# Cross attention: one weight per batch, W1 + diag(t) W4, for two of the four projected parts, and earlier loads at both ends of the stage

**Profiler page.** The page is one execution under the profiler, slowest core; times in us unless marked ns, Lnnn a source line. Parts: engine busy times, 40 slices in busy tenths (PEclk is TensorE's granted clock), DMA queues, the critical chain, the costliest instruction groups (busy, mean ns, idle before and its releaser), DMA issues. The chain is left out here.

```text
span 1611.0 us, 25885 instructions
## 1 busy us (share of the span) xinstructions
PE 1471.7 (91%) x7290; PEld 1194.2 (74%) x7290; DVE 1100.3 (68%) x1723; ACT 919.1 (57%) x1590; POOL 472.8 (29%) x402
## 2 busy tenths in 40 slices
PE   4799999999999999679999999999679999999885
PEld 3677777777877778458788878778558878787664
DVE  5788888888888888265636726635457777777896
ACT  5677767777766777236217226235146666666764
POOL 0111111111111112210040040130436666667644
PEclk9899999999999999879999999999979999999998
DMA  7766666666667666251111112013339999999987
GB/s 248 240 224 231 227 224 228 223 227 229 233 225 228 225 223 214 81 175 44 40 53 47 45 40 78 26 40 110 128 117 284 258 265 267 263 272 267 269 289 218
DMA packets 102773, 294.94 MB, mean 183 GB/s; under 512 B 18498, under 2 KB 36931, under 8 KB 95554
## 3 DMA queue, kind: packets, MB, share of 16 engines
q1 hardware_dynamic: 82722, 256.24, 47.3%
q0 software_dynamic: 20000, 38.10, 11.4%
HBM read 255.94 MB, written 34.41 MB: 180 GB/s over the span
## 5 line engine op out<-in xcount | busy, mean ns | idle before, releaser
L507 DVE TENSOR_TENSOR xa_ctx_lo<-xa_raw,xa_ctx_hi 128x1024 fp32r<-128x1024 f32 x256 | 338.5, 1348 | 63.2 <-ACT xa_ctx_hi L359 62.6
L359 ACT ACTIVATE xa_ctx_hi<-xa_raw 128x1024 fp32r<-128x1024 f32 x256 | 265.6, 1059 | 142.1 <-DMA xa_raw<-ctx_cols 68.3
L2103 DVE TENSOR_TENSOR ex_w_lo<-w_raw,ex_w_hi 128x1024 fp32r<-128x1024 f32 (+1 forms) x96 | 169.6, 1774 | 60.9 <-ACT ex_w_hi L1988 60.1
L1933 POOL DMA_INDIRECT out<-ex_y,shared_near_pair x64 | 136.7, 2136 | 105.0 <-DMA out<-ex_y,shared_near_pair 54.9
L1988 ACT ACTIVATE ex_w_hi<-w_raw 128x1024 fp32r<-128x1024 f32 (+1 forms) x96 | 142.0, 1494 | 25.1 <-PEq L820 24.0
L82 PE MATMUL ex_up<-ex_w_hi,ex_xT_hi 128*128 128x512 f32 x320 | 134.3, 420 | 11.3 <-DVE ex_w_lo L2103 8.2
L309 POOL TENSOR_TENSOR xa_var_eps<-xa_mean_var,xa_eps_pow 128x1 f32<-128x1 f32 x16 | 3.1, 192 | 473.9 <-DVE xa_mean_var L526 473.9
L84 PE MATMUL ex_up<-ex_w_hi,ex_xT_lo 128*128 128x512 f32 x320 | 126.9, 397 | 0.0
L83 PE MATMUL ex_up<-ex_w_lo,ex_xT_hi 128*128 128x512 f32 x320 | 126.0, 394 | 0.0
L82 PE MATMUL xa_scores<-xa_ctx_hi,xa_cw_hi 128*128 128x512 f32 x256 | 103.2, 403 | 6.2 <-DVE xa_cw_lo L507 6.2
L82 PE MATMUL xa_summed<-xa_ctx_hi,xa_probsT_hi 128*128 128x512 f32 x256 | 106.7, 417 | 0.3
(11 more groups left out here) (317 smaller groups left out, 3806.3 us busy)
## 6 DMA issues: line engine op xcount, KB each, us to landing
w_raw<-W_expert SPq DMA_DIRECT2D x50, 1536.0 KB, 9.4
xa_raw<-ctx_cols SPq DMA_DIRECT2D x128, 512.0 KB, 4.6
xa_raw<-ctx_rows SPq DMA_DIRECT2D x128, 512.0 KB, 4.4
out<-sa_acc SPq DMA_DIRECT2D x18, 256.0 KB, 2.0
xa_x_in<-x SPq DMA_DIRECT2D x16, 256.0 KB, 5.8
xa_raw<-W_lT SPq DMA_DIRECT2D x8, 512.0 KB, 4.6
x_rows<-xa_x SPq DMA_DIRECT2D x16, 256.0 KB, 4.9
normed_rows<-sa_xn_second SPq DMA_DIRECT2D x16, 256.0 KB, 2.0
```

The lines of the kernel that those rows point to most:

```text
L359: return nc.scalar.activation(out, src, ACT.Copy)
L507: return V.tensor_tensor(out, raw, hi.bitcast(F32), ALU.subtract)
L1933: pool.indirect_dma_start(out, bass.IndirectOffsetOnAxis(ap=pairs, axis=0), y[:, u, :], None, compute_op=ALU.add).then_inc(added, 16)
L2103: return V.tensor_tensor(out, raw, hi.bitcast(F32), ALU.subtract)
```

**Timings so far.**

| Engine | busy us in the span | share | instructions |
|---|---|---|---|
| TensorE, matmul | 1471.7 | 91% | 7290 |
| TensorE, weight load | 1194.2 | 74% | 7290 |
| VectorE | 1100.3 | 68% | 1723 |
| ScalarE | 919.1 | 57% | 1590 |
| GpSimd | 472.8 | 29% | 402 |

**Reference program.**

```python
def xattn(c, q, w_cq, b_cq, w_c, b_c, w_q, b_q, W_l, b_l):   # c: 16x128x512, q: 16x2048x512
    cq = einsum('bcd,bqd,d->bcq', c, q, w_cq) + b_cq
    s = (c @ w_c + b_c)[:, :, None] + (q @ w_q + b_q)[:, None, :] + cq
    a = softmax(s, axis=2)
    c2q_att = einsum('bcq,bqd->bcd', a, q)
    b_att = softmax(max(s, axis=2), axis=1)
    q2c_att = einsum('bc,bcd->bd', b_att, c)[:, None, :]
    x = concatenate([c, c2q_att, c * c2q_att, c * q2c_att], axis=-1)
    return x @ W_l.T + b_l                                    # W_l: 512 x 2048

x = x + xattn(layernorm(x), ctx, ...)
x = x + self_attention(layernorm(x))
x = x + experts(layernorm(x))
```

**Modification.** Two of the parts, c W1 and (c * t) W4, become one product with a weight made for each batch on VectorE, `fold`, which is split into high and low like the others. W1 and W4 stay as loaded; the other two parts of the weight are split as before. The folded product of batch b is made in step b + 1, after the first transposes of its probabilities, and the residual add moves behind it. The first batch gets lists of its own. The weight no longer passes through the context's raw buffers: it is loaded in four parts to a place of its own, between the rows of the first batch and the columns of the second. The small inputs are loaded from ScalarE's queue. In the last step, the first two pieces of the second stage's weight and its first four batches of x are loaded, and the layernorm moments of those are taken, ahead of the end of the first stage.

```diff
 # memory
-        wl_hi = m.sb("wl_hi", [P, KZ, D], F32R)
+        with nc.sbuf_tensor("xa_wl_raw", [P, KZ, D], F32) as wl_raw:
+            pass
         wl_lo = m.sb("wl_lo", [P, KZ, D], F32R)
...
+        wl_hi = m.sb("wl_hi", [P, 2 * KD, D], F32R)
+        with nc.sbuf_tensor("xa_fold", [P, KD, D], F32) as fold:
+            pass
+        fold_lo = m.sb("fold_lo", [P, KD, D], F32R)
+        fold_hi = m.sb("fold_hi", [P, KD, D], F32R)
...
 # block.sync
-            for u in range(NU):
+            def load_weights(part):
+                sp.dma_start(wl_raw[:, part * KD:(part + 1) * KD, :], W_lT[:, part * KD:(part + 1) * KD, :]).then_inc(weight_landed[part], 16)
+
+            for u in range(RAW):
                 load_cols(0, u)
-            for w in range(KZ // NJ):
-                if w < RAW:
-                    sp.wait_ge(lo_done.sem, lo_done.value(0, NU - RAW + w + 1))
-                else:
-                    sp.wait_ge(weight_lo, w - RAW + 1)
-                sp.dma_start(raw[:, w % RAW, :].rearrange("p (j d) -> p j d", j=NJ),
-                             W_lT[:, w * NJ:(w + 1) * NJ, :]).then_inc(weight_landed[w % RAW], 16)
-            for h in range(NU):
-                if h < RAW:
-                    sp.wait_ge(weight_lo, KZ // NJ - RAW + h + 1)
-                load_rows(0, h)
+            sp.dma_start(x_in[:, 1, :], x[1]).then_inc(x_landed[1], 16)
+            sp.dma_start(b_l_rows[:], b_l[None, :].to_broadcast([P, D])).then_inc(const_landed, 16)
+            for u in range(RAW, NU):
+                load_cols(0, u)
+            for h in range(RAW):
+                load_rows(0, h)
+            load_weights(1)
+            load_rows(0, 4)
+            load_rows(0, 5)
+            load_weights(2)
+            load_rows(0, 6)
+            load_rows(0, 7)
+            load_weights(0)
             load_cols(1, 0)
             load_cols(1, 1)
+            load_weights(3)
             load_cols(1, 2)
             load_cols(1, 3)
...
             step(B - 2, 0, 1)
+            sp.wait_ge(lo_done.sem, lo_done.value(B - 1, 2 * NU))
+            sp.nop(nofuse=True)
+            for n in range(2):
+                sp.dma_start(shared.xg[:, n * G:(n + 1) * G, :].rearrange("p r d -> p (r d)"),
+                             W_qkT[:, n * KH:(n + 1) * KH, :].rearrange("p k n -> p (k n)")).then_inc(shared.w_landed[n], 16)
+            sp.wait_ge(probs_turned.sem, probs_turned.value(B - 1, QC))
+            sp.wait_ge(x1_stored.sem, x1_stored.value(G - 1, 16))
+            sp.nop(nofuse=True)
+            sp.dma_start(shared.x_group[:], x1_out[0:G].rearrange("b p d -> p b d")).then_inc(shared.group_landed.sem, 16)
             step(B - 1, 1, 0)
...
 # block.gpsimd, a step
                 hold(b)
                 x_plus_bias(b, r, i)
-                token_part_low(b)
-                if more:
-                    normed_low(b + 1)
+                normed_low(b)
...
 # block.scalar
+            def fold_high(b, half):
+                act.wait_ge(folded.sem, folded.value(b, NJ * half + NJ))
                 act.wait_ge(z_done.sem, z_done.value(b, 0))
-                high(cq2c_hi[:], cq2c[:]).then_inc(cq2c_hi_done.sem, 1)
+                ks = slice(half * NJ, half * NJ + NJ)
+                high(fold_hi[:, ks, :].rearrange("p k d -> p (k d)"), fold[:, ks, :].rearrange("p k d -> p (k d)")).then_inc(fold_hi_done.sem, 1)
...
                 probsT_high(b, 2)
-                token_part(b)
-                token_part_high(b)
+                normed_high(b)
                 if more:
                     cols_high(b + 1, 2)
                     normed_turned(b + 1)
-                    normed_high(b + 1)
+                probsT_high(b, 3)
+                if more:
                     normed_weighted(b + 1)
                     normed_weighted_high(b + 1)
-                probsT_high(b, 3)
-                if more:
                     cols_high(b + 1, 3)
+                fold_high(b, 0)
+                if more:
                     cols_high(b + 1, 4)
+                fold_high(b, 1)
+                if more:
                     cols_high(b + 1, 5)
...
 # block.vector
+            def fold_in(b, k):
+                if k == 0:
+                    dve.wait_ge(q2c_steps.sem, q2c_steps.value(b, 2))
+
+                    dve.wait_ge(z_done.sem, z_done.value(b, 0))
+                V.scalar_tensor_tensor(fold[:, k, :], wl_raw[:, 3 * KD + k, :], q2c[:, k:k + 1], wl_raw[:, k, :], ALU.mult, ALU.add).then_inc(folded.sem, 1)
+
+            def fold_low(b, half):
+                dve.wait_ge(fold_hi_done.sem, fold_hi_done.value(b, half + 1))
+                ks = slice(half * NJ, half * NJ + NJ)
+                low(fold_lo[:, ks, :].rearrange("p k d -> p (k d)"), fold[:, ks, :].rearrange("p k d -> p (k d)"),
+                    fold_hi[:, ks, :].rearrange("p k d -> p (k d)")).then_inc(fold_lo_done.sem, 1)
...
                 rows_low(b, NU - 2)
                 rows_low(b, NU - 1)
+                result(b - 1)
                 sums(b)
...
                     cols_low(b + 1, 0)
                     cols_low(b + 1, 1)
+                fold_in(b, 0)
+                fold_in(b, 1)
+                probsT_low(b, 3)
+                if more:
+                    normed_weighted_low(b + 1)
                     cols_low(b + 1, 2)
-                probsT_low(b, 3)
-                if more:
-                    normed_weighted_low(b + 1)
-                    for u in range(3, NU):
+                fold_in(b, 2)
+                fold_in(b, 3)
+                if more:
+                    cols_low(b + 1, 3)
+                fold_low(b, 0)
+                if more:
+                    cols_low(b + 1, 4)
+                fold_low(b, 1)
+                if more:
+                    for u in range(5, NU):
                         cols_low(b + 1, u)
...
             step(B - 2, 0, B // 2 - 1, True)
             step(B - 1, 1, B // 2 - 1, False)
+            group_moments()
+            result(B - 1)
...
 # block.tensor
+            def project_folded(b):
+                pe.wait_ge(cT_lo_done.sem, cT_lo_done.value(b, 1))
+                pe.wait_ge(fold_lo_done.sem, fold_lo_done.value(b, 2))
+                for k in range(KD):
+                    ks = slice(k * P, (k + 1) * P)
+                    made = product(nc, projected[:], (cT_hi[:, ks], cT_lo[:, ks]), (fold_hi[:, k, :], fold_lo[:, k, :]), False, k == KD - 1)
+                made.then_inc(z_done.sem, 1)
...
+            def from_third_turn(b, more):
+                if more:
+                    turn_normed(b + 1)
+                turn_probs(b, 3)
+                gather(b, 2)
+                gather(b, 3)
+                after_gathers(b, more)
...
                 turn_probs(b, 1)
-                pe.wait_ge(x1_done.sem, x1_done.value(b, 0))
-                pe.wait_ge(cT_lo_done.sem, cT_lo_done.value(b, 1))
-                pe.wait_ge(weight_lo, KZ // NJ)
-                project(0, cT_hi, cT_lo, True, False).then_inc(c_projected.sem, 1)
+                project_folded(b - 1)
                 spread_maximum(b)
                 gather(b, 0)
                 sum_tokens(b)
                 turn_probs(b, 2)
                 gather(b, 1)
-                if more:
-                    turn_normed(b + 1)
-                gather(b, 2)
-                turn_probs(b, 3)
-                pe.wait_ge(cq2c_lo_done.sem, cq2c_lo_done.value(b, 1))
-                project(3, cq2c_hi, cq2c_lo, False, False).then_inc(c_projected.sem, 1)
-                gather(b, 3)
...
+                from_third_turn(b, more)
...
 # second stage: weight pieces 0 and 1, x and its moments are there; pieces are staged in xg
-        stage = [probs[:].rearrange("p h n -> p (h n)"), probsT[:].rearrange("p h n -> p (h n)")]
+        stage = [shared.xg[:, n * G:(n + 1) * G, :].rearrange("p r d -> p (r d)") for n in range(2)]
...
-            load_weights(0)
-            load_weights(1)
+            load_weights(2)
+            load_weights(3)
...
-            first_inverse_spread(0)
+            pool.wait_ge(xnT_lo_done.sem, xnT_lo_done.value(0, G))
+            pool.nop(nofuse=True)
+            nc.gpsimd.memset(spread[0][0][:].bitcast(F32), 0.0)
+            nc.gpsimd.memset(spread[0][1][:].bitcast(F32), 0.0).then_inc(setup, 1)
             zero_spread(0)
```

More of the change, by code:

```diff
@@ L84, in product, with cross_attention @@
     return nc.tensor.matmul(out, sl, mh, start=False, stop=last)
-def cross_attention(nc, x, ctx_rows, ctx_cols, w_cq, w_c, w_q, b_cq, b_c, b_q, W_lT, b_l, ident_in, x1_out):
+H = 16
+HD = D // H
+E = 32
+TOPK = 4
+CAP = 1024
+G = 4
+NG = B // G
+HE = 256
+KH = HE // P
+W13 = KD * 2 * HE
+W2 = KH * D
+TOKENS = B * P
+ROWS_OUT = TOKENS + 2 * P
+KEPT = 2 * P
+STATIC = 2 * E
+FAR = E * KEPT
+FAR_EACH = CAP - KEPT
+NONE = FAR + E * FAR_EACH
+SLOTS = NONE + P
+DROPPED = 2 * NONE
+RING = 4
+ROWS = 2 * RING
+EARLY = 2
+FAR_ROWS = 2 * ROWS
+NBLOCKS = 64
+TURNS = NBLOCKS // FAR_ROWS
+@dataclass
+class Shared:
```

(197 more changed lines are left out.)

273 lines of the change are left out of this document (112 added, 161 removed).

**Forecast.** TensorE was taken to bound the first stage before the change, VectorE after it. From 1614.5 us, 8 at the start and 13 at the join came off and 4 over 14 batches were added: 1597 us, range 1574 to 1615.

**After the run.** Slower: a run takes 1.8% more time than it did.

The changed kernel takes 1646.37 us (median of 4 runs, 1632.94 to 1652.26) against 1614.97 us for the kernel before: the ratio is 1.0176, with a 95% interval of 1.0117 to 1.0235. It is slower by 31 us, above the range of the prediction.

The account below looks back on a forecast made before the run.

Parts of the forecast that it names:

- TensorE sets the pace, and would allow 36.8 us a batch: First stage, steady part: TensorE, busy 195.54 us of 200, sheds 12 matmuls, 2.6 us a batch, alone allowing 36.8 us.
- VectorE's longest wait is mostly slack that the new work fills: First stage: VectorE's 3.6 us a batch wait for high context parts mostly absorbs the fold's passes; a batch takes 39.6 us.
- 8 us are won at the start: First 40 us, TensorE idle 22.7: separately placed weights, fewer conversions and consts off the path return about 8 us.
- 13 us are won at the join: Between the stages, TensorE idle 11 us before 680 and 15 after: early second-stage inputs, moments and weights return about 13.
- The strongest rival: First stage: VectorE's waits but the first stay whole, passes add waits; 41.3 us a batch, about 1623 us; slower: 0.12.

**Why the prediction was wrong.**

It forecast 1597 us, faster; 1646.37 us was measured. The main cause is the passes that build the batch's weight: they lengthen VectorE's in-order list, and a batch of the first stage grew from 39.42 us to 42.40. With these passes left out of the changed kernel a batch took 39.94 us and the kernel 1606.06. VectorE's passes alone, added to the kernel before with every matmul kept, made a batch 3.4 us longer. At full clock the three steps can be put side by side: 39.4 us in the kernel before, 38.9 with the new lists and no passes (three batches of one execution), 41.2 with the passes and a filled wait; the falling clock makes it 42.4. So of the 3.0 us lost, the passes cost some 2.3 and the clock 1.2, and the 12 matmuls saved, with the new order, gave back no more than 0.5.

- **TensorE sets the pace, and would allow 36.8 us a batch.** This premise failed. With 11 of the 12 matmuls taken out of the kernel before and nothing else touched, a batch took 39.52 us in place of 39.42, and the kernel 1618.45 us, a ratio of 1.0025; the batches in which the clock stayed full took 39.48. TensorE, busy 98% of the time, had work that just filled its waits for VectorE: where the matmuls had been, it then waited 2.5 us for a VectorE pass that ended about as long after the row maximum as before, 19.2 to 20.1 us against 19.2 to 19.3. The Trainium skill, Perfetto Trace Analysis, section Identifying the Most-Contended Engine, judges TensorE's headroom by the arithmetic done against the peak and by the busy share of its weight loads, and not by that of its matmuls. In the kernel before, weight loads were busy 157.30 us of 200, just under VectorE's 162.14: nearly a tie, but it points the way that the run went.
- **VectorE's longest wait is mostly slack that the new work fills, so a batch takes 39.6 us and 4 us are lost in all.** This is the step of the sum that failed. The pace did pass to VectorE, but a batch took 42.40 us, and the last 14 batches, from the second row maximum on, lost 42.0 us in place of 4. The forecast left 2.2 us a batch for VectorE's waits; they measured 6.6, against 7.1 in the kernel before, so the work grew by 3.5 us and the waits gave up only 0.5 of that. The wait for the high context parts did shrink, from 3.6 us a batch to 1.8. That for the transposed probabilities grew from 2.4 to 3.6, and most of this came with the new order of the lists: the residual add of 0.68 us, which had filled part of that time, was moved behind it, and with the passes left out the wait was still 3.1. VectorE's work was overstated (37.4 forecast, 401.50 / 480 x 42.40 = 35.5 measured), though the passes themselves took 5.4 us against 5.5 forecast: the low parts of the context became shorter. With the right work and the waits of before the sum would have been 42.6.
- **The clock was missing from the sum.** TensorE waited 3.1 us a batch for the low part of the turned context sum, and then ran most of the next part at half speed (628 ns a matmul in the median, 395 before). With 12 idle matmuls put into that wait the granted clock stayed at 1.00, a batch took 41.22 us and the kernel 1629.75. So 1.2 of the 3.0 us a batch came by way of the clock. The wait that brought the clock down was one for VectorE, and the fill does not bring the kernel back to the time before. With the passes left out, a batch whose wait brought the clock down took 40.3 us, one whose wait did not 38.9.
- **8 us are won at the start.** The row maximum is taken once a batch; the first came 2.9 us earlier and the second 8.2: the size was right. The first batch's list was also made shorter, and no run tells its share from that of the loads. **13 us are won at the join.** From the last result to the second stage's first transpose it was 17.7 us before and 5.5 after, 12.2 gained. The gap shrank as forecast, but 1.8 us were lost ahead of the last result and 2.8 us in the second stage behind it.
- **The strongest rival, 41.3 us a batch and 1623 us,** named the mechanism that came nearest, waits that stay and passes that add to them. It was given too little weight, it left 3.9 us a batch for the waits, and its price left out the clock.

The passes' cost did not go away with another order: with the two low parts put at the end of VectorE's step the kernel took 1646.28 us. Two things stay open. In the kernel before VectorE worked only 32.0 of the 39.42 us and waited for ScalarE and TensorE in the rest, while ScalarE waited 67.7 us of 480 for the context's transfers; which link of this loop sets the 39.4 us, and whether more raw buffers would shorten it, was not tried. Nor was how far a lighter list on VectorE would bring a batch down before TensorE binds.

**What to carry to other kernels.**

An engine that is 98% busy is not the bound if its list only fills its waits for another engine that runs in order. Busy time and waits add up to the period on every engine, so the sum alone proves nothing: ask which waits would stay if the work changed. Before moving work from the busiest engine to a less busy one, take the work away alone, and add it alone: here the first bought nothing and the second cost 3.4 us a batch. Waits for a round trip through other engines need not be slack: here 7.1 us of them became 6.6 when 5.4 us of work was added. Where a change opens a wait in a dense TensorE stage, put the clock into the sum: here a wait of 3.1 us was followed in every batch by 7 or more slow matmuls.

**What the runs showed of the hardware.**

VectorE and GpSimd stood in each other's way. In the kernel after, VectorE's subtraction of the mean, 128x512, took 1.59 us where it took 0.54 before, while a GpSimd pass over SBUF ran. Timelines of VectorE and GpSimd, kernel after:

```profile
347.78 1.59 DVE L642 TENSOR_SCALAR xa_c<-xa_x_in,xa_mean_var,xa_rstd 128x512 f32<-128x512 f32 x1
...
347.80 1.29 POOL L400 TENSOR_TENSOR xa_cT_lo<-xa_cT_held,xa_cT_hi 128x512 fp32r<-128x512 f32 x1 [0.48 <-ACT xa_cT_hi L431]
```

And of the kernel before, where a low part of 128x1024 took 2.31 us in place of 1.22:

```profile
343.42 2.31 DVE L507 TENSOR_TENSOR xa_ctx_lo<-xa_raw,xa_ctx_hi 128x1024 fp32r<-128x1024 f32 x1
...
342.45 2.20 POOL L334 TENSOR_TENSOR xa_cT_lo<-xa_cT,xa_cT_hi 128x512 fp32r<-128x512 f32 x1
```

The GpSimd pass ends at 344.65 us, and 344.65 + 1.1 is where the VectorE pass ends, as if it had begun only then. The same subtraction on GpSimd took 2.20 us between VectorE passes and 1.29 in the kernel after. The Trainium skill, SBUF — State Buffer, section Who interferes with whom, says that a VectorE instruction with two SBUF inputs contends with a GpSimd instruction that reads SBUF, that a `tensor_scalar` in a two-port mode can contend with GpSimd too, and that the pair of ports is locked as a whole: whoever issues first has it, and the other is blocked. The second pair of rows agrees with blocking: GpSimd came first there by 0.97 us. In the first pair the starts are 0.02 us apart, and they do not show which came first.

The mean low part of the context was 1.28 to 1.35 us in the three kernels that have GpSimd's token part and 1.22 in the four that do not. So the change saved some 2 us of VectorE's time a batch there. It gave 1.05 us of it back, as the GpSimd low part that is left now meets the subtraction of the mean (1.59 us on the average, 0.54 before). About 1 us a batch is what softened the loss.

The same wait did not always bring the clock down. In the kernel before with 11 matmuls a batch left out, TensorE waited 2.54 or 2.55 us in each of 13 batches; in eight of them 7 or 8 matmuls behind it ran at half speed, in five none did.
